# Last steps of slot attention written out in new engine orders, and the update's high halves taken first

### What does this kernel compute?

```python
slots = layernorm(x); k = rmsnorm(ctx) @ Wk.T; v = rmsnorm(ctx) @ Wv.T
for _ in range(3):
    q = rmsnorm(slots) @ Wq.T
    attn = softmax(einsum('bkd,bmd->bkm', q, k) * SCALE, axis=-2)     # over the slots
    attn = attn / (attn.sum(-1, keepdims=True) + EPS)                 # over the tokens
    updates = einsum('bkm,bmd->bkd', attn, v)
    slots = gru_cell(updates, slots, ...)        # r, z by sigmoid, n by tanh
x = x + slots
y = layernorm(x)
probs = softmax(y @ router_w.T); top two of 8 experts
out = x + sum over experts of weight * (gelu(y @ w1[e].T) @ w2[e].T)
```

### What does the change do?

1. `update` is cut in two. `update_hi` waits for the cast alone and does the 36 matmuls whose moving side is the high half; `update_lo` waits for POOL's low half and does the other 24. In rounds 3 to 22 they stand one behind the other where `update` stood.
2. The loop ends with round 22. What rounds 23 to 27 held is written out by hand on each engine, in another order. POOL does no multiplication by the inverse for steps 22 and 23: DVE does (`divide_by_sums`).
3. The products of the last set (11) with the GRU's weights go to bank 0 of `score_ps` and not to that of the other sets (`gate_bank`), and have semaphores of their own; `z_gate` and `zh` are doubled.
4. The transposed norms of tiles 0 to 2 and of tile 3 go to different banks; copies, high and low halves are done for 336 and for 112 columns apart, and the low half reads the bank.
5. For the next pass: POOL takes the root for batch 0 (`root_ctx`) behind tile 0's, and multiplies (`multiply_ctx`) behind tile 3's; the sum of squares of batch 1 stands behind the low halves on DVE.

TensorE:

```diff
+            def update_hi(i, s):
+
                 b, gs = s % PAIR, s // GROUP
-                wait(pe, attn_ready, nth(i, STEPS, s + 1))
+                wait(pe, attn_hi_ready, nth(i, STEPS, s + 1))
                 if s % GROUP == 0:
                     wait_reuse(pe, h_ready, i, GSTEPS, gs - 1)
...
+            def update_lo(i, s):
+                b, gs = s % PAIR, s // GROUP
+                wait(pe, attn_ready, nth(i, STEPS, s + 1))
...
-                for n in range(ROUNDS):
+                for n in range(STEPS - 1):
...
-                    if LAG <= n < STEPS + LAG:
-                        update(i, n - LAG)
-                    if n + 1 < STEPS:
-                        scores(i, n + 1)
+                    if n >= LAG:
+                        update_hi(i, n - LAG)
+                        update_lo(i, n - LAG)
+                    scores(i, n + 1)
...
+                update_hi(i, STEPS - 4)
+                update_lo(i, STEPS - 4)
+                gates_of_slots(i, LAST)
+                gates_of_slots(i, LAST - 1)
+                update_hi(i, STEPS - 3)
+                update_lo(i, STEPS - 3)
+                update_hi(i, STEPS - 2)
+                update_hi(i, STEPS - 1)
+                update_lo(i, STEPS - 2)
+                turn_slots(i, 1)
+                update_lo(i, STEPS - 1)
+                gates_of_updates(i, LAST - 1)
+                gates_of_updates(i, LAST)
+                turn_ffn_input(i, 0)
+                turn_slots(i, 2)
+                turn_slots(i, 3)
+                turn_ffn_input(i, 1)
+                turn_ffn_input(i, 2)
+                turn_ffn_input(i, 3)
```

ACT, behind the loop (`square_ctx` is for the next pass):

```diff
+                gate_tanh(i, LAST - 2)
+                gate_of_state(i, LAST - 2)
+                attn_hi(i, STEPS - 3)
+                exponentials(i, STEPS - 1)
+                halve_ghn(i, LAST)
+                candidate(i, LAST - 2)
+                halve_ghn(i, LAST - 1)
+                if more:
+                    square_ctx(i + 1, 0)
+                attn_hi(i, STEPS - 2)
+                attn_hi(i, STEPS - 1)
+                if more:
+                    square_ctx(i + 1, 1)
+                gate_tanh(i, LAST - 1)
+                gate_of_state(i, LAST - 1)
+                candidate(i, LAST - 1)
+                gate_tanh(i, LAST)
+                gate_of_state(i, LAST)
+                candidate(i, LAST)
```

POOL, behind the loop:

```diff
+                keep_slots(i, LAST - 2)
+                attn_lo(i, STEPS - 3)
+                attn_lo(i, STEPS - 2)
+                attn_lo(i, STEPS - 1)
+                rstd_tile(i, 0)
+                if more:
+                    root_ctx(i + 1, 0)
+                keep_slots(i, LAST - 1)
+                keep_slots(i, LAST)
+                for t in range(1, RT):
+                    rstd_tile(i, t)
+                if more:
+                    multiply_ctx(0)
```

DVE:

```diff
+            def divide_by_sums(i, s):
+                wait(dve, rden_ready, nth(i, STEPS, s + 1))
+                a = soft[0:TP, s % 4]
+                nc.vector.tensor_tensor(a, a, rden[0:TP, s % 2].unsqueeze(2).to_broadcast([TP, CHUNKS, SLOTS]),
+                                        ALU.mult).then_inc(soft_ready, 1)
...
+                maxima(i, STEPS - 1)
+                slot_sums(i, STEPS - 2)
+                subtract_maxima(i, STEPS - 1)
+                lower_sums(i, STEPS - 2)
+                invert_sums(i, STEPS - 2)
+                before_candidate(i, LAST - 2)
+                slot_sums(i, STEPS - 1)
+                divide_by_sums(i, STEPS - 2)
+                lower_sums(i, STEPS - 1)
+                invert_sums(i, STEPS - 1)
+                divide_by_sums(i, STEPS - 1)
+                scale_candidate(i, LAST - 2)
+                new_slots(i, LAST - 2)
+                divide_update(i, LAST - 1)
+                add_slots(i, 0)
+                if more:
+                    sum_squares(i + 1, 0)
+                divide_update(i, LAST)
+                before_candidate(i, LAST - 1)
+                add_slots(i, 1)
+                before_candidate(i, LAST)
+                scale_candidate(i, LAST - 1)
+                new_slots(i, LAST - 1)
+                norm_tile(i, 0)
+                scale_candidate(i, LAST)
+                new_slots(i, LAST)
...
+                for t in range(1, RT):
+                    norm_tile(i, t)
...
+                if more:
+                    sum_squares(i + 1, 1)
                 router_probs(i)
```

More of the change, by code:

```diff
@@ L722, in body @@
                     if gs is not None:
[L724 to L726 removed]
+                        halve_ghn(i, gs)
                     if done is not None:
[L728 to L730 removed]
@@ L731, in body @@
-                    if n < STEPS:
-                        wait(act, shift_ready, nth(i, STEPS, n + 1))
-                        nc.scalar.activation(soft[0:TP, n % 4], soft[0:TP, n % 4], ACT.Exp, scale=1.0 / QK_UP)\
-                            .then_inc(exp_ready, 1)
-                    if more and early_at(n + 1) is not None:
-                        square_ctx(i + 1, early_at(n + 1))
+                        candidate(i, done)
+                    exponentials(i, n)
                     if m is not None:
@@ L1024, in body @@
             def body(i, more):
                 chain.enter(PRO + i * PER)
-                for n in range(ROUNDS):
-                    gs, done, m, s = gates_at(n), slots_at(n), queries_at(n), n - 1
-                    if n < STEPS:
-                        banks = score_ps[0:TP, 2 * (n % 2):2 * (n % 2) + 2, 0:HALF * SLOTS]\
-                            .rearrange("p h (c k) -> p h c k", k=SLOTS)
-                        wait(dve, scores_ready, nth(i, STEPS, n + 1))
-                        nc.vector.tensor_reduce(top[0:TP, n % 2], banks, AX_X, ALU.max).then_inc(max_ready, 1)
+                for n in range(STEPS - 1):
+                    gs, done, s = gates_at(n), slots_at(n), n - 1
+                    maxima(i, n)
@@ L1068, in body @@
-                    if done is not None:
-                        wait(dve, cand_scaled, nth(i, GSTEPS, done + 1))
-                        wait(dve, zh_ready, nth(i, GSTEPS, done + 1))
-                        nc.vector.tensor_tensor(h[:, done % NG, :], zh[:, :], z_cand_home(done), ALU.subtract).then_inc(h_ready, 1)
-                    if 0 <= s < STEPS:
-                        wait(dve, den_scaled, nth(i, STEPS, s + 1))
-                        wait_reuse(dve, soft_ready, i, STEPS, s - 1)
-                        nc.vector.reciprocal(rden[0:TP, s % 2], dup_ps).then_inc(rden_ready, 1)
@@ L1083, in body @@
-                    if n >= STEPS and tile_done_at(n) is not None:
-                        norm_tile(i, tile_done_at(n) - 1)
-                    if more and early_at(n) is not None:
-                        sum_squares(i + 1, early_at(n))
-                add_slots(i, RT - 1)
-                norm_tile(i, RT - 2)
-                norm_tile(i, RT - 1)
-                wait(dve, y_hi_ready, nth(i, 1, 1))
-                wait(dve, cols_ready, nth(i, LN_PER, 2))
-                nc.vector.tensor_tensor(ycols16[:, LO, :], ycols[:, :], ycols16[:, HI, :], ALU.subtract)\
-                    .then_inc(y_split, 1)
+                    if s >= 0:
+                        slot_sums(i, s)
@@ new lines, in body @@
+                new_slots(i, LAST)
+                add_slots(i, 2)
+                add_slots(i, 3)
+                for t in range(1, RT):
+                    norm_tile(i, t)
+                for n, (cols, bank) in enumerate(((slice(0, FIRST_TILES), score_ps[:, 3, 0:FIRST_TILES]),
+                                                  (slice(FIRST_TILES, PW), score_ps[:, 2, 0:ROWS]))):
+                    wait(dve, y_hi_ready, nth(i, 2, n + 1))
+                    wait(dve, cols_ready, nth(i, LN_PER, n + 2))
+                    nc.vector.tensor_tensor(ycols16[:, LO, cols], bank, ycols16[:, HI, cols], ALU.subtract)\
+                        .then_inc(y_split, 1)
```

271 lines of the change are left out of this document (167 added, 104 removed).

### Where does the old version spend its time?

How to read it: one execution, slowest core, us unless ns; L and a number is a source line. 1 busy time by engine, 2 the same in 40 slices (tenths; PEclk the granted TensorE clock), 3 DMA queues, 4 the chain that set the end, 5 groups by cost and what they waited for, 6 DMA issues and landing times.

```text
span 777.6 us, 28408 instructions
## 1 busy us (share of the span) xinstructions
PE 615.5 (79%) x12300; PEld 531.2 (68%) x12300; DVE 660.0 (85%) x1370; ACT 495.0 (64%) x964; POOL 512.2 (66%) x434
## 2 busy tenths in 40 slices
PE   2566699986868699995777789996677779998697
PEld 1455699974545699984455689996355579997475
DVE  4777799995999889996899789998699779998565
ACT  3666366764877457764878456765786637765475
POOL 5984478887566278888467278888495458888000
PEclk9876899996898799998978889999798879999799
DMA  9673300000876900000487630000197600000000
GB/s 190 145 193 97 82 3 4 5 3 13 161 162 121 209 8 5 3 4 13 98 183 149 145 84 4 4 5 2 42 212 161 116 22 4 4 4 4 1 1 13
DMA packets 89927, 52.04 MB, mean 67 GB/s; under 512 B 75907, under 2 KB 84755, under 8 KB 89803
## 3 DMA queue, kind: packets, MB, share of 16 engines
q1 hardware_dynamic: 89803, 50.23, 30.1%
HBM read 30.29 MB, written 0.92 MB: 40 GB/s over the span
## 4 chain that ended last, share of the span: by engine, by line
DVE 48%; PE 20%; issue 14%; ACT 8%; POOL 6%; DMA 3%; SPq 1%; POOLq 0%; DVEq 0%; ACTq 0%
DVE score_ps L1039 8%; PE score_ps L509 6%; DVE inv_sum L1078 5%; DVE ctx_rows L887 5%; DVE soft L1057 5%; DVE top L1032 5%; DVE hidden L1100 3%; DVE ssq L883 3%; DVE rden L1075 2%; PE upd_ps L496 2%; POOL ctx_raw L791 2%; PE score_ps L496 2%; PE upd_ps L462 2%; DVE upd L1081 2%; DVE npre L1046 2%
## 5 line engine op out<-in xcount | busy, mean ns | idle before, releaser
L854 POOL TENSOR_TENSOR soft<-soft,rden 125x672 f32<-125x672 f32 x96 | 126.1, 1314 | 59.4 <-DVE rden L1075 59.2
L848 POOL TENSOR_TENSOR attn<-soft,attn 125x672 f16<-125x672 f32 x96 | 140.6, 1465 | 35.9 <-ACT attn L719 35.5
L509 PEld LDWEIGHTS score_ps<-w_t,hidden 128*128 128x128 f16 x1536 | 102.2, 105 | 88.7 <-DVE hidden L1100 74.2
L509 PE MATMUL score_ps<-w_t,hidden 128*128 128x128 f16 x1536 | 117.7, 232 | 51.7 <-DVE hidden L1100 51.1
L449 PE MATMUL score_ps<-qk,ctx_cols 128*128 128x56 f16 x3456 | 112.3, 192 | 8.8 <-DVE rden L1075 6.4
L462 PE MATMUL upd_ps<-attn,ctx_rows 126*128 126x56 f16 x3456 | 108.3, 189 | 11.8 <-POOL attn L848 11.5
L462 PEld LDWEIGHTS upd_ps<-attn,ctx_rows 126*128 126x128 f16 x3456 | 105.5, 97 | 14.3 <-POOL attn L848 13.9
L449 PEld LDWEIGHTS score_ps<-qk,ctx_cols 128*128 128x128 f16 x3456 | 103.9, 99 | 9.7 <-issue 9.0
L791 POOL TENSOR_TENSOR ctx_raw<-ctx_raw,ctx_rstd 125x1536 f32<-125x1536 f32 x32 | 101.2, 3163 | 2.5
L719 ACT CAST attn<-soft 125x672 f16<-125x672 f32 x96 | 71.6, 746 | 43.5 <-POOL soft L854 43.5
L733 ACT ACTIVATE soft<-soft 125x672 f32<-125x672 f32 x96 | 73.2, 762 | 40.0 <-DVE soft L1057 39.5
(11 more groups left out here) (144 smaller groups left out, 1186.0 us busy)
## 6 DMA issues: line engine op xcount, KB each, us to landing
ctx_raw<-in_ctx_dram SPq DMA_DIRECT2D x32, 672.0 KB
soft<-in_L_ffn_w_dram SPq DMA_DIRECT2D x16, 256.0 KB, 4.9
ctx_raw<-in_ctx_dram SPq DMA_DIRECT2D x32, 78.0 KB
x_in<-in_x_dram SPq DMA_DIRECT2D x4, 224.0 KB, 2.6
out_dram<-acc SPq DMA_DIRECT2D x4, 224.0 KB, 2.9
ctx_cols<-ctx_rows SPq DMA_TRANSPOSE x24, 7.4
soft<-in_L_xattn_gru_wih_dram SPq DMA_DIRECT2D x1, 192.0 KB, 3.8
soft<-in_L_xattn_gru_whh_dram SPq DMA_DIRECT2D x1, 192.0 KB, 4.4
```

Of the source, the lines that this page charges most:

```text
L509: mm = pe.matmul(score_ps[:, 2 + e % 2, t * D:(t + 1) * D], hidden[:, n % HRING, hp, t * ROWS:t * ROWS + D], w2_t[:, wp, e, c * D:(c + 1) ...
L848: nc.gpsimd.tensor_tensor(attn[0:TP, s % 3, LO], soft[0:TP, s % 4], attn[0:TP, s % 3, HI], ALU.subtract).then_inc(attn_ready, 1)
L854: nc.gpsimd.tensor_tensor(a, a, rden[0:TP, s % 2].unsqueeze(2).to_broadcast([TP, CHUNKS, SLOTS]), ALU.mult).then_inc(soft_ready, 1)
```

### What were the times without the change?

| | us |
|---|---|
| median of 3 runs (779.99 to 782.31) | 780.38 |
| the profiled execution | 780.16 |
| its span, first to last instruction | 777.6 |
| maxima of step 23 to the first gelu, first pass | 26.72 |
| the same, second pass | 26.36 |
| the same, last pass | 25.40 |

### What was predicted before the run?

DVE was taken to bound rounds 0 to 22 and a cross-engine chain the last steps. Start of a pass -6.0, last steps -5.5 and experts +3.9 sum to -7.6 us: 772.8 us on the median's scale, range 764.5 to 777.5.

### Did it help?

Change in run time: -1.0%.

The changed kernel takes **771.88 us** (median of 4 runs, 771.39 to 775.18). The kernel before, run beside it on the same chip, takes 781.35: the ratio is 0.9896 [0.986, 0.9933]. The forecast was 772.8, with a range of 764.5 to 777.5. The profiled execution took 771.99 us, with a span of 770.16.

The account below looks back on a forecast made before the run.

Parts of the forecast that it names:

- Start of a pass: Up to step 4's maxima: high-half matmuls start behind the cast, gaining 1.5 us in each of four passes, -6.0 us.
- update(0) ... at 2.80/60 a matmul: First update of a pass: 36 matmuls end at 89.23, the other 24 at 90.35, so scores(4) comes 1.56 us earlier.
- Later rounds give nothing: Rounds after the start: no gain, since TensorE arrives after the low half is done and DVE is full.
- One sign of being wrong: The prediction is wrong if rounds 5 to 22 take longer than they did before.
- The split itself: Every update: one more semaphore wait (96 in all) and no more matmuls, costed at nothing.
- The last steps: Step 23's maxima to first gelu: 25.7 us in passes 1 to 3, 22.3 in the last, -5.5 us in sum.
- I take POOL as first: Last norm, passes 1 to 3: POOL's next-batch multiplication starts before DVE's norm, which ends 2.4 us later.
- The rival with the norm first: DVE's last norm starts ahead of POOL's multiplication: 2.4 us less in three passes, 765.6 us; chance 12%.
- Its other consequence, near 774: By the skill's rule, norms of tiles 1 and 2 would wait out POOL's powers, some 0.4 us a pass.
- The experts: After gelu: DVE's search for the largest waits 1.3 us for POOL's batch 1 multiplication in three passes, +3.9 us.
- The rival in which the wait is covered: Experts: ACT, not DVE, sets the next 15 us, hiding the 1.3 us wait: 768.9 us; chance 15%.
- One more collision a pass: Experts: DVE's low halves of the context meet POOL's multiplication, +2.4 us x 3, 780.0 us; chance 10%.

Follow-up runs that it names:

- e2: Changed kernel, but in the loop the high half of the update waits for the low half too, leaving only the rewritten last steps: 778.96 us, ratio 0.9982.
- e1: Kernel before with only the update split into high and low halves, last steps in their old order: 776.55 us, ratio 0.9952.
- e5: Changed kernel with the products of steps 22 and 23 moved back from DVE to POOL: 787.18 us, ratio 1.0071.
- e3: Changed kernel with one more wait on POOL, so its first context product starts after DVE's last norm: 766.6 us, ratio 0.984.
- e4: Changed kernel with one search of the largest probability moved up to directly behind the router's probabilities on DVE: 767.61 us, ratio 0.9851.
- e7: e3 with the next pass's sum of squares moved from ahead of the router's probabilities to behind them: 768.12 us, ratio 0.9817.

### Why the prediction held, step by step

- **Start of a pass (-6.0).** The sum held: -5.98 in the profile, 5.3 by e2, 4.6 by e1. The earlier start of TensorE was right too (1.54, forecast 1.56). The way from there was another. The step "update(0) ... at 2.80/60 a matmul" took TensorE at its lower clock; since it no longer idles there, the clock rose sooner in three passes of four, and step 4 came 2.34, 1.66, 2.57 and 2.76 earlier (from the maxima of step 0), not 1.56. "Later rounds give nothing" was wrong the other way: at step 6 the lead was 1.55, 1.28, 0.71 and 1.99. From there both kernels run alike (63.70 and 63.80 us to step 23 in the first pass). Two errors of opposite sign nearly cancelled; that the sum came out at -5.98 is luck. One sign of being wrong showed in part: from step 5 to step 23 the rounds took 68.23 and 68.24 in the first and last pass, 0.65 more than before. It is this lead that shrinks, and no cost of every round, as the time from step 6 on shows.
- **The split itself "at nothing".** No wait costs anything round by round (63.70 to 63.83 from step 6 to step 23, before 63.80 to 64.06). But in the third pass TensorE stood still for 1.66 ahead of the fourth gate matmul (and for 0.94 in the second, among the scores). It did so at that matmul, for 0.5 to 2.2 us, in the profiles of all eight kernels with the split whose code was not shifted, and in neither of the two without the split, which come to that place 12.8 to 12.9 behind step 0; the eight had the matmul ahead of it at 10.2 to 11.3.
- **The last steps (-5.5, measured -4.80).** The chain was 0.35 late at the low halves, whose casts came 0.2 late, and 0.5 late at gelu in the first pass. The product on DVE took the 0.85 that was assumed. The other bound, 1.2 a pass for a product of 1.46, did not come into play. What a product left on POOL would have cost was mis-sized ahead of e5 (1.6 a pass): it shows 2.0 to 4.2. That the last set's own bank was needed, no run shows apart.
- **"I take POOL as first".** Right in passes 1 to 3 with 0.06 to 0.07 us in between, and e3 shows that this order alone cost about 2.4 a pass. The rival with the norm first was forecast at 765.6; e3, which forces it, takes 766.6. The rule of the Trainium skill that was weighed there (SBUF — State Buffer, section "Who interferes with whom") holds for the large operations in every run here. Its other consequence, near 774, did not come: the norms of tiles 1 and 2 took 0.32 to 0.35 beside POOL's roots of 0.54.
- **The experts (+3.9, measured +3.54).** 1.18 for the search was right: VectorE came to the context's first low half 7.20 behind gelu and not 6.03. Three times 1.17 is the sum, but it came as +0.62, +0.86 and +2.03, so no single pass confirms it. The rival in which the wait is covered is refuted by e4 so far as VectorE's time is carried through there. One more collision a pass did not come here (10 of 32 low halves took over 3.5 us before and after). In the third pass of e1 a norm, and in e7 the second search, did meet a product.
- **The chances.** They don't quite follow from the rivals: no change is 10 + 3 = 13 and slower 5, not 12 and 6.

What stays open: why 1.44 us less on VectorE made the experts 2 us shorter in the second and third pass of e4, why the third pass's experts vary as they do, and what holds step 6 beside POOL's row.

### What carries over to other kernels?

Where an operation of one engine holds off one of another, as POOL's product did a norm here (2.77 us for a work of 0.34), look at who starts first in each pair of neighbours, down to a tenth of a microsecond. If the short operation is the one that others wait for, one more wait on the long one's engine can buy most of the long one's length (here some 5 us for one line, by the medians, and 12 with a search moved into idle time as well). A reordering of many operations can hide its own gain: take its parts one by one, and look in the next stage for what it gave back. And an operation moved to an engine with time to spare can be worth more than the difference of its two durations, if the engine that it leaves works in turn with others: 3.9 us in the first pass here, 2.2 of it in POOL's row, for two times 0.46. When an edit moves an operation out of a collision, find a place with no collision (here the last pass) and take off what it gains there.
